# Rotary projections of an attention layer: keys of four chunks in four column groups, normalization on ScalarE, rotation in place

**Profile.** One profiled execution on the slowest core, in us unless ns is written; L12 is line 12 of the kernel. 1 busy time (PEld: TensorE's weight loads), 2 busy tenths in 40 slices (PEclk: granted clock), 3 DMA queues, 4 the chain that ended last, 5 costly groups with the idle time before them and its releaser, 6 DMA issues. The chain is left out here.

```text
span 1529.8 us, 30099 instructions
## 1 busy us (share of the span) xinstructions
PE 1327.0 (87%) x8000; PEld 776.4 (51%) x8001; DVE 1092.8 (71%) x2023; ACT 893.8 (58%) x2013; POOL 316.3 (21%) x335
## 2 busy tenths in 40 slices
PE   3687999999999999999998468969996569879993
PEld 2432333333333333333333255559996356579993
DVE  4869899999999899999972376745553766535554
ACT  5420788888888888888876454425453533334551
POOL 1250000000000000000000115744443007734442
PEclk9895999999999999999999688989998679989997
DMA  6954232323332333222210001122222101122225
GB/s 217 345 154 142 82 85 76 94 89 94 102 94 94 100 103 103 71 87 91 84 52 4 16 1 35 53 59 63 59 61 86 48 2 51 52 63 60 60 55 174
DMA packets 77638, 128.54 MB, mean 84 GB/s; under 512 B 17002, under 2 KB 54512, under 8 KB 75912
## 3 DMA queue, kind: packets, MB, share of 16 engines
q1 hardware_dynamic: 68864, 110.76, 24.3%
q0 software_dynamic: 8704, 16.93, 3.4%
HBM read 65.75 MB, written 62.40 MB: 84 GB/s over the span
## 5 line engine op out<-in xcount | busy, mean ns | idle before, releaser
L922 DVE TENSOR_REDUCE attend_maxima<-attend_s 128x1 f32<-128x1024 f32 x512 | 601.8, 1220 | 62.7 <-PE attend_s L816 59.8
L987 ACT ACTIVATE attend_weights<-attend_st 128x512 f32<-128x512 f32 x1024 | 531.9, 599 | 129.8 <-PE attend_st L841 126.8
L841 PE MATMUL attend_st<-mix_q,mix_k 64*128 64x512 f32 x1024 | 370.5, 448 | 3.2 <-ACT attend_weights L987 2.0
L841 PEld LDWEIGHTS attend_st<-mix_q,mix_k 64*128 64x128 f32 x1024 | 169.1, 185 | 325.9 <-ACT attend_weights L987 295.1
L816 PE MATMUL attend_s<-mix_k,mix_q 64*128 64x512 f32 x1024 | 311.6, 465 | 16.4 <-DVE attend_maxima L922 10.7
L853 PE MATMUL attend_pv<-attend_weights,attend_v 128*32 128x512 f32 x2048 | 273.6, 606 | 1.7
L1588 POOL DMA_INDIRECT results<-moe_y,moe_index x144 | 141.3, 982 | 186.9 <-DVE moe_y L1366 180.7
L1349 DVE TENSOR_TENSOR moe_hidden<-moe_silu,moe_up 128x352 f32<-128x352 f32 x144 | 75.1, 521 | 125.0 <-ACT moe_silu L1554 123.3
L1554 ACT ACTIVATE moe_silu<-moe_gate 128x352 f32<-128x352 f32 x144 | 66.9, 464 | 148.5 <-PE moe_up L1459 148.5
L816 PEld LDWEIGHTS attend_s<-mix_k,mix_q 64*128 64x128 f32 x1024 | 126.8, 191 | 48.2 <-DVE attend_maxima L922 31.9
L797 POOL COPY attend_v<-mix_values 128x256 f32 (+1 forms) x16 | 6.4, 400 | 606.7 <-PE attend_pv L853 605.4
(11 more groups left out here) (207 smaller groups left out, 1817.3 us busy)
## 6 DMA issues: line engine op xcount, KB each, us to landing
regions<-filler SPq DMA_DIRECT2D x58, 585.0 KB, 4.8
mix_q<-query_halves SPq DMA_DIRECT2D x64, 256.0 KB
moe_rows<-regions SPq DMA_DIRECT2D x144, 65.0 KB, 1.8
mix_q<-query_halves SPq DMA_DIRECT2D x128, 64.0 KB
mix_pairs<-results SPq DMA_DIRECT2D x8, 1024.0 KB, 8.5
query_halves<-mix_q_parts SPq DMA_DIRECT2D x16, 256.0 KB, 4.2
mix_k<-key_halves SPq DMA_DIRECT2D x64, 64.0 KB
attended_sums<-attend_o_sb SPq DMA_DIRECT2D x128, 18.0 KB
```

The source lines that it names most:

```text
L841: pe.matmul(st_ps[m % BANKS][:, :], k2[n % 2][rows, kt * P:(kt + 1) * P], q2[n % 2][rows, half, g, :], start=True, stop=True).then_inc(s[" ...
L922: dve.reduce_max(maxima[:, half, r % 2, r // 2, t:t + 1], s1_ps[m % 2][:, :], AX.X)\
L987: act.activation(weights[kt % 2][:, r, :], st_ps[(kt * 4 + r) % BANKS][:, :], ACT.Exp, scale=SCALE)\
```

**Timings so far.**

| | us |
|---|---|
| time, median of 3 runs (lowest to highest) | 1534.05 (1532.72 to 1534.25) |
| the profiled execution's own time | 1531.6 |
| its span in the profile | 1529.8 |
| last statistics of the stage before (VectorE) | 61.4 |
| end of the last projection matmul (TensorE) | 109.3 |
| last split of the keys (VectorE) ends | 112.6 |
| first matmul of the attention stage | 115.0 |

**Reference program.**

```
x = x + 0.5 * token_mix(layernorm(x))
...
h = layernorm(x)                           # (x - mean) / sqrt(var + eps)
q = rope(heads(h @ w_q, 16))               # 16 query heads of 8
k = rope(heads(h @ w_k, 4))                # 4 key heads of 8: w_k has only 32 columns
v = heads(h @ w_v, 4)
attn = softmax(q @ k.T / sqrt(8))          # not causal, each key head serves 4 query heads
x = x + merge(attn @ v) @ w_o
...
# rope: [t1*cos - t2*sin, t1*sin + t2*cos] on the two halves of each head
```

**Modification.**

1. The keys are no longer computed chunk by chunk. At the fourth chunk of a quad TensorE runs four matmuls side by side in one PSUM bank, one for each group of 32 columns, for `w_k`, and then four for the swapped `w_k`. The turned rows have to live that long: `xt` has 6 buffers in place of 3, and its reuse waits for the keys and the values that read it.
2. The normalization of the rows moves from VectorE (`tensor_scalar`) to ScalarE (`chunk_norm`, an activation with scale and bias for each row).
3. The sum of the rotation overwrites its first operand: `rot` is `q_cos`, `k_rot` is `k_cos`. VectorE may thus write the cosine product of a chunk only when GpSimd has split the chunk two before (`q_split2`), where it had to wait for that chunk's addition (`q_rotated`).

```diff
-    XT, QB, QUAD = 3, units.BUFFERS, units.QUAD
+    QB, QUAD = units.BUFFERS, units.QUAD
+    XT, SPARE = QUAD + 2, 3
...
-        q_sin, rot = (pair(n) for n in ("q_sin", "rot"))
+        q_sin, rot = pair("q_sin"), q_cos
...
-        k_rot = spare[:, 4 + XT, :]
+        k_cos = k_rot = spare[:, 4 + SPARE, :]
...
# GpSimd
                     pool.wait_ge(s["q_turned"], n + 1)
-                    wait_if(pool, s["q_split2"], n - 1)
                     pool.tensor_tensor(rot[c][:, :], q_cos[c][:, :], q_sin[c][:, :], ALU.add).then_inc(s["q_rotated"], 1)
...
# VectorE
-            def norm(n):
-                if n < CHUNKS:
-                    wait_if(dve, s["turned"], n - 1)
-                    for j in range(TC):
-                        tile = n * TC + j
-                        last = dve.tensor_scalar(xn[n % 2][:, j, :], k.x[:, tile, :], k.mean[:, tile:tile + 1],
-                                                 k.rstd[:, tile:tile + 1], ALU.subtract, ALU.mult)
-                    last.then_inc(s["xn_ready"], 1)
-
-            for n in range(3):
-                norm(n)
...
                     dve.wait_ge(s["q_ready"], n + 1)
-                    wait_if(dve, s["q_rotated"], n - 1)
+                    wait_if(dve, s["q_split2"], n - 1)
                     dve.tensor_tensor(q_cos[c][:, :], q_ps[c][:, :], cos[:, columns], ALU.mult)
                     dve.tensor_tensor(q_sin[c][:, :], qs_ps[c][:, :], sin[:, columns], ALU.mult).then_inc(s["q_turned"], 1)
-                norm(n + 3)
                 if n % QUAD == QUAD - 1:
-                    dve.wait_ge(s["k_ready"], n + 1)
+                    dve.wait_ge(s["k_ready"], n // QUAD + 1)
...
# TensorE
                 if n >= 0:
-                    wait_if(pe, s["k_turned"], n // QUAD)
-                    pe.matmul(key_ps[quad, :], w["k"][:, :], xt[n % XT][:, :], start=True, stop=True)
-                    pe.matmul(keys_ps[quad, :], w["k_swap"][:, :], xt[n % XT][:, :], start=True, stop=True)\
-                      .then_inc(s["k_ready"], 1)
+                    if n % QUAD == QUAD - 1:
+                        wait_if(pe, s["k_turned"], n // QUAD)
+                        for bank, part in ((key_ps, "k"), (keys_ps, "k_swap")):
+                            for q in range(QUAD):
+                                last = pe.matmul(bank[q * 32:(q + 1) * 32, :], w[part][:, :], xt[(n - QUAD + 1 + q) % XT],
+                                                 start=True, stop=True)
+                        last.then_inc(s["k_ready"], 1)
...
# ScalarE
+            def norm(n):
+                if n < CHUNKS:
+                    wait_if(act, s["turned"], n - 1)
+                    chunk_norm(k, act, xn[n % 2], n).then_inc(s["xn_ready"], 1)
+
+            norm(0)
+            norm(1)
             for n in range(-2, CHUNKS + 1):
                 if n + 2 < CHUNKS:
                     act.wait_ge(s["turned"], n + 3)
-                    wait_if(act, s["v_ready"], n)
+                    if n + 2 >= XT:
+                        act.wait_ge(s["k_ready"], (n + 2 - XT) // QUAD + 1)
+                        act.wait_ge(s["v_ready"], n + 3 - XT)
                     act.activation(xt[(n + 2) % XT][:, :], turn_ps[:, :], ACT.Copy).then_inc(s["xt_ready"], 1)
+                    norm(n + 4)
```

More of the change, by code:

```diff
@@ L475, in project_stage @@
         xn = [spare[:, c, :].rearrange("p (t d) -> p t d", d=D) for c in range(2)]
-        xt = [spare[:, 2 + c, :] for c in range(XT)]
-        q_cos = [spare[:, 2 + XT + c, :] for c in range(2)]
-        q_sin, rot = (pair(n) for n in ("q_sin", "rot"))
+        xt = [spare[:, 2 + c, :] for c in range(SPARE)] + [k.sb(f"xt{c}", [P, CH], ctx=ctx)[:, :] for c in range(SPARE, XT)]
+        q_cos = [spare[:, 2 + SPARE + c, :] for c in range(2)]
+        q_sin, rot = pair("q_sin"), q_cos
         cos, sin = k.sb("cos", [P, T], ctx=ctx), k.sb("sin", [P, T], ctx=ctx)
-        cos_k, sin_k, k_cos, k_sin = (k.sb(n, [P, CH], ctx=ctx) for n in "cos_k sin_k k_cos k_sin".split())
-        k_rot = spare[:, 4 + XT, :]
+        cos_k, sin_k, k_sin = (k.sb(n, [P, CH], ctx=ctx) for n in "cos_k sin_k k_sin".split())
+        k_cos = k_rot = spare[:, 4 + SPARE, :]
         turn_ps = k.ps("turn", [P, CH], ctx)
@@ L575, in _ @@
                 if n >= 0:
-                    c, quad = n % 2, slice(n % QUAD * 32, (n % QUAD + 1) * 32)
+                    c = n % 2
                     pe.wait_ge(s["xt_ready"], n + 1)
```

**After the run.** The kernel needs nearly the same time, 0.19% less.

The changed kernel takes 1530.38 us (median of 20 runs, 1528.95 to 1531.79) against 1533.28 us for the kernel before (20 runs): ratio 0.9981, 95% interval 0.9974 to 0.9988, so 2.9 us faster. The profiled executions lie closer together than the medians (span 1529.5 us after, 1529.8 us before): the one of before was among its fastest, the one of after on the slow side of its own.

What follows compares the result with a forecast made beforehand. It took TensorE to bound the projections, with rotation's ring pacing them after the change and a DMA chain setting attention's start. First matmul 6 us earlier, passed to the end: 1534 - 6 = 1528 us, range 1524 to 1531.5.

Steps and rivals of the forecast that it cites:

- TensorE's relief of about 10 us: Projections: eight chunks' key products, 14.7 us on TensorE, shrink to four rounds, 4.3 us, freeing about 10 us.
- The attention behind is paced as before, so what is gained at its first matmul passes to the end: Attention stage: its pace stays unchanged, so the 6 us gained at its start reach the end, 1534 to 1528 us.
- The four column groups: Key products on TensorE: groups run side by side at 1.07 us a round, so the keys need four rounds, 4.3 us.
- The ring of the rotation in place: Projections: cosine product waits for GpSimd's split of an earlier chunk; paces the stage at 3.85 us a chunk, before 4.6 to 5.1.
- Queries of the fourth chunk split at 90.5, keys at 91, loads from 96: Key hand-off: splits at about 90.5 and 91 instead of 96 to 97, store at 91.5, loads at 96, matmul at 109.
- Key store to first load in 4.5 us: Key hand-off through DRAM: store begins at about 91.5 us and the loads at 96.
- Thirteen us from the first load to the matmul, and a stage end that hides behind it: Attention's start: DMA chain of 13 us keeps its length, only its beginning moves; projections' own end, near 105, hides behind it.
- TensorE, waiting, is granted the lower clock and the key store slips by 5 us: Projections, strongest way to a slower end: waiting on the ring, chunk about 6.5 us, time 1539 us; slower given 0.05.

**Why the prediction came out as it did.**

The prediction was 1528 us, 6 us faster, in a range of 1524 to 1531.5; measured were 1530.38 us and a gain of 2.9 us. The direction and the range held, the size was twice too large. The direction held in part by luck: TensorE's relief of about 10 us, which the prediction gave as the main reason, brought nothing that the runs resolve, and the move of the normalization, to which it gave one sentence and no price, brought the gain.

**Main cause of the gain.** It is the move of the normalization from VectorE to ScalarE. That move alone, made in the kernel before, gives a ratio of 0.9979 (95% interval 0.9970 to 0.9988), as much as the whole change with 0.9981 (0.9974 to 0.9988) as far as the intervals tell; the whole change with the normalization put back on VectorE gives 0.9997 (0.9988 to 1.0006). On VectorE the normalization was 20.7 us of busy time, most of it between the products of the rotation, with a mean of 821 ns for a tile of 128x128; on ScalarE it is 13.0 us, 481 ns a tile, on an engine with room. VectorE's tiles were long only beside GpSimd. In the kernel before:

```profile
76.88 1.29 POOL L526 TENSOR_TENSOR project_rot<-mix_attended,project_q_sin 128x512 f32<-128x512 f32 x1 [1.28 <-DVE project_q_sin L558]
76.98 1.28 DVE L545 TENSOR_SCALAR mix_attended<-x,mean,rstd 128x128 f32<-128x128 f32 x1
...
78.14 1.26 POOL L535 TENSOR_TENSOR mix_q_parts<-project_rot,mix_q_parts 128x512 fp32r<-128x512 f32 x1
78.18 1.30 DVE L545 TENSOR_SCALAR mix_attended<-x,mean,rstd 128x128 f32<-128x128 f32 x1
```

Two of the four tiles of a chunk took 1.28 and 1.30 us and ended within 0.1 us of the GpSimd instruction that they met; the other two took 0.33 us each, and the twelve tiles at the start of the stage, with GpSimd idle, 0.34 to 0.35 us.

In the changed kernel the keys of the first four chunks are stored to DRAM 2.9 us earlier (94.48 instead of 97.37), the loads that the attention waits for start 1.8 us earlier, and its first matmul comes 2.05 us earlier, in one traced execution of each kernel. The move of the normalization alone gave 1.1, 1.1 and 1.5 us of this, and 2.3 us in the median against 2.9.

**The attention behind is paced as before, so what is gained at its first matmul passes to the end: right for the medians, not for each execution.** Each against the kernel before measured beside it, the medians fell by 2.9 us for the change (first attention matmul 2.05 us earlier), 2.3 us for the normalization alone (1.5), 0.5 us with the normalization back on VectorE (0.2), and 2.7 us with the keys computed chunk by chunk (2.4). The two traced executions differ: the changed kernel was 2.05 us ahead at the first matmul, 1.1 us ahead at 842 us (ScalarE's table load at 841.31 instead of 842.44) and 0.2 us at 1300 us. From the first matmul to the end of the span the traced executions of all seven kernels took 1414.3 to 1416.6 us; that of the changed kernel was the longest, and two kernels that keep nearly all of the change were the shortest.

**TensorE, busy almost without a break, bounds the projections, and its relief of some 10 us is what pays: wrong.** The four column groups do what was said of them: the keys of four chunks took 1.86 us (about 2.1 were expected), where one chunk alone had taken 1.84. But with the keys computed chunk by chunk again TensorE ended its projections 5.3 us later, and still the first attention matmul came at 112.56 instead of 112.93 us. That kernel took 1530.06 us, a ratio of 0.9988 (0.9979 to 0.9997) against 0.9981 (0.9974 to 0.9988) with the groups: the difference, about 1 us, is within what these intervals leave open. A busy share near 100% said that TensorE was full; it did not say that the key hand-off waited for it.

**The ring of the rotation in place (VectorE's products, GpSimd's addition and split, then the next product) paces the stage at 3.85 us: right for part of it.** Cosine products stood 3.98 us apart (79.32 to 83.30), released by GpSimd's split, and again 3.95 to 3.98 us apart from 94.37 on. Between these stretches, while ScalarE waited for the store told of below, they stood 6.63 us apart (87.74 to 94.37). In the kernel before they had stood 4.64 to 6.44 us apart, where the prediction said 4.6 to 5.1. The rotation in place was not undone by itself. The ring's first turn came later than the step implied: the first cosine product stood at 70.37 us instead of 69.09, mostly because ScalarE took 3.19 us to normalize the first eight tiles and VectorE had taken 2.14. The Trainium skill, "ScalarE: Activation LUTs", section "What ACT_TABLE_LOAD costs", gives for an activation with immediate scale and bias 186 ns plus 0.833 ns per element, and some 93 ns more for each operand taken from a [128,1] pointer: 479 ns for 128 elements with both from pointers, as an estimate from that page. This trace agrees, with a mean of 481 ns.

**Queries of the fourth chunk split at 90.5, keys at 91, loads from 96: the step that failed.** Measured were 91.6 (end of GpSimd's split), 93.8 (VectorE's split of the keys) and 100.1 us. The prediction looked at compute and at the queue's order, and left out that ScalarE's next query split waits until the first query store has landed, because it writes the same buffer. Before the change ScalarE came later than that store. After it, ScalarE stood still for 5.48 us, until 92.58, with the key split next in its program; the sum that it was to split was ready at 90.37, so the store held it for 2.2 us. With the key split moved ahead of that wait the first attention matmul came at 111.16 instead of 112.93, and the kernel took 1528.72 us; with half of the constant rows taken out of the DMA queue in that stage, the query stores landed in 2.5 us instead of 6.4, ScalarE did not wait for a store, the matmul came at 110.74 and the kernel took 1528.55 us. Against the kernel before measured beside them these two are 4.0 and 4.2 us faster, where the change is 2.9 us faster; the intervals of the ratios overlap. By the traces (1.77 and 2.19 us at the matmul) about half of the missing 3.9 us (matmul at 112.93, forecast 109) is this wait.

**Key store to first load in 4.5 us: a term of the sum that was too small.** It took 5.62 us (94.48 to 100.10), against 4.54 before; with the key split first 5.57, with fewer constant rows 5.73. In the three further kernels, which issue the key store at 95.08 or later, it was 4.53 to 4.55. Where the key store came early, it landed more slowly; what it met in the queue was not isolated. This is 1.1 us. The remaining 1 us or less of the 3.9 is of the size of the ring's later start; no run isolates it.

**Thirteen us from the first load to the matmul, and a stage end that hides behind it: right.** It was 12.83 us (100.10 to 112.93) against 13.07, while compute was over by 108.3. Nearly four us in which hardly an engine works, ended for TensorE by a DMA's landing, show that the limit here is the way through DRAM.

**TensorE, waiting, is granted the lower clock and the key store slips by 5 us: the clock came, the slip did not.** Windows of the changed kernel (us of the stretch; PE, PEld, DVE, ACT and POOL busy with their counts; granted TensorE clock; DMA share; GB/s):

```profile
88.00:94.70 6.70, 3.56 (x18) 1.97 (x16) 1.97 (x4) 2.09 (x7) 2.48 (x2) 1.00 0.64 241
94.70:98.90 4.20, 4.18 (x12) 2.13 (x12) 1.53 (x3) 0.63 (x1) 2.49 (x2) 0.61 0.59 140
```

TensorE had been busy for little more than half of 6.7 us, waiting behind ScalarE, and then got 0.61 of its clock, partly the lower level of 1.2 GHz. The key store had been issued at 94.48, before the clock fell, so only later chunks became slower, and their compute was over at 108.3, before the loads had landed.

**What to carry to other kernels.**

When a faster engine moves a hand-off earlier, ask what its next instruction waits for that used to be long done: here a buffer still being stored, behind constant rows that had been loaded first in the same queue. Put the instruction that feeds the hand-off ahead of the one that may wait, and keep bulk transfers that are needed only later out of the queue in front of it. And price a relief on the engine whose delay the hand-off shows, by undoing one part at a time: a TensorE busy almost without a break took 5.3 us longer again without a later hand-off.

**What the runs showed of the hardware that was not expected.**

A store's landing depends strongly on what was put into the same queue before it: 256 KB of queries landed in a median of 6.4 us behind all constant rows and in 2.5 us with half of them moved away. The Trainium skill, "DMA: Bandwidth & Descriptors", section "Queues, rings and completion order", says that each DMA engine takes the descriptors of a ring in order and that the semaphore's increment lands only after all earlier writes of that engine; the drop from 6.4 to 2.5 us agrees with it.

In the changed kernel's attention the clock came back at about the same time after the start as in the kernel before, not at the same instruction. The timeline of TensorE there, one round of values:

```profile
159.12 1.73 PE L854 MATMUL attend_pv<-attend_weights,attend_v 128*32 128x512 f32 x8
```

The round at 159.12 still ran slowly (1.73 us); the same round before began at 160.86 and took 1.06 us. So 1 us of the 2.05 that this execution had gained was gone again. The seven traced executions, with the instant at which the granted clock goes from 0.50 (the level of 1.2 GHz) to 1.00 (2.4 GHz) there, in us:

| kernel | first attention matmul | clock at 1.00 from | span |
|---|---|---|---|
| before | 114.98 | 160.46 | 1529.8 |
| the change | 112.93 | 160.51 | 1529.5 |
| the change, key split ahead of the waiting query split | 111.16 | 156.05 | 1525.6 |
| the change, half of the constant rows later | 110.74 | 157.73 | 1526.8 |
| the change, keys chunk by chunk | 112.56 | 157.51 | 1526.8 |
| the change, normalization on VectorE | 114.78 | 160.10 | 1529.7 |
| before, normalization on ScalarE | 113.45 | 160.05 | 1529.1 |

The clock came back 44.9 to 47.6 us after the first attention matmul, and the end of the span followed 1369.0 to 1369.6 us later. Of the 42 us from 118 to 160 us, at the lower level, TensorE was busy for 32.3 us before and 32.8 us after the change. So in these traces the end of an execution goes with the return of the clock more closely than with the first matmul; what sets the return was not tested. A gain of 2 us is therefore read from medians and from the stage itself, not from the spans of two executions.
